# The causal masks of the row maxima: all of them added by VectorE

**Profiler page.** One profiled execution on the slowest core, in us unless ns is written; L12 is line 12 of the kernel. 1 busy time (PEld: TensorE's weight loads), 2 busy tenths in 40 slices (PEclk: granted clock), 3 DMA queues, 4 the chain that ended last, 5 costly groups with the idle time before them and its releaser, 6 DMA issues. The chain is left out here.

```text
span 719.3 us, 15740 instructions
## 1 busy us (share of the span) xinstructions
PE 585.8 (81%) x4104; PEld 411.9 (57%) x4105; DVE 520.4 (72%) x1552; ACT 424.9 (59%) x765; POOL 373.4 (52%) x580
## 2 busy tenths in 40 slices
PE   3778999999999999998665650489999999999900
PEld 2443555555555555554364550368888888888800
DVE  5967877888788888886058999846666666666597
ACT  2562888888888888887420543145555555555532
POOL 5120566666666666655336003356666666666325
PEclk9995999999999999999975555779999999999965
DMA  5100122222222222222397710011111111112185
GB/s 154 29 5 23 53 77 79 82 82 79 82 79 78 78 78 78 78 77 86 111 277 234 239 45 0 0 39 48 47 48 44 44 46 45 44 48 45 31 209 149
DMA packets 52935, 56.99 MB, mean 79 GB/s; under 512 B 8480, under 2 KB 34592, under 8 KB 52896
## 3 DMA queue, kind: packets, MB, share of 16 engines
q1 hardware_dynamic: 47216, 45.96, 22.6%
q0 software_dynamic: 4672, 9.45, 4.8%
q10 hardware_dynamic: 1008, 1.11, 0.6%
HBM read 25.04 MB, written 17.56 MB: 59 GB/s over the span
## 5 line engine op out<-in xcount | busy, mean ns | idle before, releaser
L448 DVE CUSTOM_DVE_ANT_0 b_unused<-b_max_ps,b_above 128x512 f32<-128x512 f32 (+2 forms) x384 | 186.0, 512 | 55.3 <-PE b_max_ps L482 50.1
L646 POOL TENSOR_SCALAR_AFFINE_SELECT b_probs<-b_probs 128x256 f32<-128x256 f32 (+1 forms) x320 | 109.3, 361 | 128.1 <-ACT b_probs L596 93.6
L596 ACT ACTIVATE b_probs<-b_ab_ps 128x1024 f32<-128x1024 f32 x128 | 131.1, 1027 | 24.9 <-PE b_ab_ps L510 22.6
L482 PE MATMUL b_max_ps<-k_bf,q_own 128*128 (+4 forms) x512 | 132.9, 316 | 8.6 <-DVE b_above_bf L455 4.4
L1230 POOL DMA_INDIRECT y_rows<-d_y,dst x72 | 70.9, 984 | 55.4 <-DVE d_y L1397 55.4
L510 PE MATMUL b_ab_ps<-q_pack,b_k_own 128*128 128x512 f32 (+2 forms) x384 | 97.0, 361 | 0.6 <-ACT b_probs L596 0.6
L540 PE MATMUL b_o_ps<-b_probs,v_aug 128*32 128x512 f32 (+3 forms) x1024 | 95.7, 448 | 1.2 <-POOL b_probs L646 1.1
L482 PEld LDWEIGHTS b_max_ps<-k_bf,q_own 128*128 128x128 bf16 x512 | 42.7, 99 | 86.7 <-DVE b_row_max L448 71.2
L1383 DVE TENSOR_TENSOR d_g<-d_silu,d_ps 128x512 f32<-128x512 f32 x72 | 49.5, 688 | 54.5 <-ACT d_silu L1331 33.7
L1224 POOL DMA_INDIRECT d_h<-h_rows,src x72 | 69.7, 968 | 34.9 <-issue 21.5
L510 PEld LDWEIGHTS b_ab_ps<-q_pack,b_k_own 128*128 128x128 f32 x384 | 69.2, 194 | 13.4 <-issue 2.2
(11 more groups left out here) (201 smaller groups left out, 1121.4 us busy)
## 6 DMA issues: line engine op xcount, KB each, us to landing
sums<-out_T SPq DMA_DIRECT2D x32, 256.0 KB, 2.0
k_pack<-k_hi SPq DMA_DIRECT2D x64, 64.0 KB, 2.0
q_pack<-q_hi SPq DMA_DIRECT2D x64, 64.0 KB
w_lo<-in_w_T SPq DMA_DIRECT2D x4, 1024.0 KB, 8.7
d_y_both<-y_rows SPq DMA_DIRECT2D x8, 512.0 KB, 7.2
a_x<-in_x SPq DMA_DIRECT2D x4, 512.0 KB, 7.9
q_own<-q_bf SPq DMA_DIRECT2D x128, 8.0 KB
k_pack<-k_lo SPq DMA_DIRECT2D x32, 64.0 KB, 1.9
```

The lines of the kernel that those rows point to most:

```text
L448: last = nc.vector.tensor_tensor_reduce(unused[:, at, c:c + n], max_ps[at][:, c:c + n], above[:, L - n:L], 1.0, -LOWEST, ALU.add, ALU.max, ...
L482: last = nc.tensor.matmul(bank[:, c:c + 128 * (i + 1)], q_own[:, gv, j, i * 128:(i + 1) * 128], k_bf[:, bass.ds(bv * L, 128 * (i + 1))], s ...
L596: nc.scalar.activation(probs[:, g % 2, j // 2, 1024 * (j % 2):1024 * (j % 2 + 1)], ab_ps[:, 1024 * (j % 2):1024 * (j % 2 + 1)], ACT.Exp, s ...
L646: nc.gpsimd.affine_select(out=p, in_=p, pattern=pattern, compare_op=ALU.is_ge, fill=0.0, base=0, channel_multiplier=-1).then_inc(masked, 1)
```

**Starting point.**

| what | before |
|---|---|
| median of 3 runs | 721.25 us (719.62 to 721.69) |
| the profiled execution | 721.05 us, span 719.3 us |
| TensorE matmul busy over the span | 585.8 us (81%) |
| VectorE / ScalarE / GpSimd busy | 520.4 / 424.9 / 373.4 us |
| 170 to 240 us (attention): TensorE / VectorE / ScalarE / GpSimd | 69.51 / 56.34 / 58.53 / 42.86 us of 70 |
| granted TensorE clock there | 1.00 |
| reductions of L442, 100 to 310 us | 48, so 24 units, 8.75 us each |
| products of L485, 100 to 310 us | 94 recorded, 18.0 us, mean 219 ns |
| first product of L482 held up by the cast of L455 | 4.4 us, once |

**Task.**

```python
qkv = x @ W_qkv + b_qkv
q, k, v = jnp.split(qkv, 3, axis=-1)      # each to (B, H, L, DK)
scores = jnp.einsum('bhqd,bhkd->bhqk', q, k) / np.sqrt(DK)
causal = jnp.tril(jnp.ones((Lx, Lx), dtype=bool))
scores = jnp.where(causal[None, None], scores, -jnp.inf)
attn = jax.nn.softmax(scores, axis=-1)
out = jnp.einsum('bhqk,bhkd->bhqd', attn, v)
```

**Change tried.** The products of TensorE with the mask are gone. The two 256 column blocks of fills 4 and 9 are reduced as the others are: by one instruction each that adds the mask and takes the maximum. The bf16 copies of the identity and of the mask go as well, and TensorE's wait for them at the start of attention.

```diff
             def maxima(v, par):
                 for f, parts in enumerate(FILLS):
                     dve.wait_ge(fill_done, v * NF + f + 1)
                     at = f % 2
-                    if masked_by_pe(parts):
-                        last = nc.vector.reduce_max(row_max[:, par, 1, parts[0][0]:parts[0][0] + 2],
-                                                    max_ps[at][:].rearrange("p (j n) -> p j n", j=2), AX.X)
-                    else:
-                        dve.sem_inc(filled, 1)
-                        for j, i, c in parts:
-                            n = 128 * (i + 1)
-                            last = nc.vector.tensor_tensor_reduce(...)
+                    dve.sem_inc(filled, 1)
+                    for j, i, c in parts:
+                        n = 128 * (i + 1)
+                        last = nc.vector.tensor_tensor_reduce(unused[:, at, c:c + n], max_ps[at][:, c:c + n], above[:, L - n:L], 1.0,
+                                                              -LOWEST, ALU.add, ALU.max, row_max[:, par, i, j:j + 1])
                     last.then_inc(red_done, 1)
 
-            nc.vector.tensor_copy(ident_bf[:], ident[:]).then_inc(const_cast, 1)
             nc.vector.memset(above[:, 0:L - 128], 0.0).then_inc(const_cast, 1)
             dve.wait_ge(const_in, 16)
-            nc.vector.tensor_copy(above_bf[:], above[:, L - 128:L]).then_inc(const_cast, 1)
-            dve.wait_ge(const_cast, 3)
+            dve.wait_ge(const_cast, 1)
...
         @block.tensor
         def _(pe):
-            pe.wait_ge(const_cast, 3)
...
                 for j, i, c in FILLS[f]:
-                    by_pe = masked_by_pe(FILLS[f])
                     last = nc.tensor.matmul(bank[:, c:c + 128 * (i + 1)], q_own[:, gv, j, i * 128:(i + 1) * 128],
-                                            k_bf[:, bass.ds(bv * L, 128 * (i + 1))], start=True, stop=not by_pe)
-                    if by_pe:
-                        last = nc.tensor.matmul(bank[:, c + 128 * i:c + 128 * (i + 1)], ident_bf[:], above_bf[:],
-                                                start=False, stop=True)
+                                            k_bf[:, bass.ds(bv * L, 128 * (i + 1))], start=True, stop=True)
                 last.then_inc(fill_done, 1)
```

More of the change, by code:

```diff
@@ L347, in attention_phase @@
         above, unused = sb("above", [128, L]), sb("unused", [128, 2, L])
-        ident_bf, above_bf = sb("ident_bf", [128, 128], BF16), sb("above_bf", [128, 128], BF16)
         ab_ps, c_ps, o_ps = pb("ab_ps", 2048), pb("c_ps", 512), pb("o_ps", 512)
@@ L388, in uses @@
             return b * 2 + g // 2 + 1
-        def masked_by_pe(parts):
-            return all(i == 1 for _, i, _ in parts)
         @block.sync
@@ L440, in maxima @@
                     at = f % 2
-                    if masked_by_pe(parts):
-                        last = nc.vector.reduce_max(row_max[:, par, 1, parts[0][0]:parts[0][0] + 2],
-                                                    max_ps[at][:].rearrange("p (j n) -> p j n", j=2), AX.X)
-                    else:
-                        dve.sem_inc(filled, 1)
-                        for j, i, c in parts:
-                            n = 128 * (i + 1)
-                            last = nc.vector.tensor_tensor_reduce(unused[:, at, c:c + n], max_ps[at][:, c:c + n], above[:, L - n:L], 1.0,
-                                                                  -LOWEST, ALU.add, ALU.max, row_max[:, par, i, j:j + 1])
+                    dve.sem_inc(filled, 1)
[3 more added lines that the diff above has]
+                                                              -LOWEST, ALU.add, ALU.max, row_max[:, par, i, j:j + 1])
                     last.then_inc(red_done, 1)
-            nc.vector.tensor_copy(ident_bf[:], ident[:]).then_inc(const_cast, 1)
             nc.vector.memset(above[:, 0:L - 128], 0.0).then_inc(const_cast, 1)
             dve.wait_ge(const_in, 16)
-            nc.vector.tensor_copy(above_bf[:], above[:, L - 128:L]).then_inc(const_cast, 1)
-            dve.wait_ge(const_cast, 3)
+            dve.wait_ge(const_cast, 1)
             maxima(0, 0)
```

**After the run.** Run time went down by 0.54%.

The kernel after the change takes 717.28 us (median of 12 runs, 713.87 to 720.96), the kernel before 720.76 us (median of 12, 719.31 to 724.02). The ratio is 0.9946 with a 95% interval of 0.9923 to 0.9969: 3.5 us less by the medians, 3.9 us by the ratio.

A forecast was written before the change was run, and what follows sets the result against it. The prediction took TensorE to bound the kernel. A saving of 3.8 us from the middle fill and at most about 1 us at the start of attention, with VectorE's extra work nearly free, gave 716.5 us (712.5 to 721.5).

The forecast's parts named there:

- The terms for the two places: Fills in mid-unit and at unit end: 0.12 us each, the first reaching the end (3.8 us over 32 units), the second mostly lost.
- the 1 us of the start: Start of attention: no cast of L455, saving at most about 1 us, since VectorE needs the same mask.
- TensorE gets back 0.06 us for each product: Four mask products per unit: 0.06 us each, 0.24 us per unit, 7.7 us over 32 units at the most.
- VectorE's two reductions cost what one did: Per fill: two 256 wide reductions take 0.70 us against 0.69 us, last result read some 0.08 us later; nearly free.
- The fill at the end of the unit gives nothing: Unit end: transposition of the maxima waits for ScalarE's exponentials of L601, so most of the 0.12 us is lost.
- Bound by TensorE, busy 99%: Causal attention: TensorE's matmuls fill 99% of every stretch between 100 and 310 us, tied closely to VectorE.
- The term of the middle fill: Mid-unit fill: matmuls behind it are held up by nothing else, so 0.12 us reaches the end, 3.8 us over 32 units.
- The way to a slower kernel: Last reduction's later end sets the transposes: 0.09 us twice per unit, 5.8 us, about 726 us; chance of slower 0.12.

**Why the prediction was right.**

The forecast was 716.5 us (712.5 to 721.5), from 721.25 us: 3.8 us less for the mask products in the middle of each unit, next to nothing for those at its end, nothing for VectorE's extra work, and up to about 1 us less at the start of attention. Measured were 717.28 us beside 720.76 us, 0.5% less. The terms for the two places held, with their reasons; VectorE's work has a small price, and the 1 us of the start isn't shown.

**The main cause.** TensorE's products with the mask stood in two places of a unit (one batch and four heads), and only one of them, the fill in the middle (fill 4), was on the path. Taking the two products away there makes TensorE's next product start 0.12 us sooner, and the whole unit is that much shorter. The period of a unit, from one negation of the maxima on ScalarE to the next, was 8.79 us before. With only the middle fill changed it was 8.67 us, and the kernel took 717.32 us beside 720.46 us (ratio 0.9964, 0.9946 to 0.9982); the full change gives 8.68 us. With only the fill at the end of the unit changed, it stayed at 8.80 us and the kernel took 720.33 us (ratio 1.0007, 0.9993 to 1.0021).

**TensorE gets back 0.06 us for each product, not the recorded 219 ns.** This held. In the trace after, two products fewer shorten the stretch from fill 4 to the next product from 0.44 to 0.32 us. Over the stretches between 100 and 310 us the granted clock was 1.00, the higher of the two levels, 2.4 GHz. The Trainium skill ("TensorE: Matmul & The Clock Gate", section "Wait — 56ns, not 53.3ns?") gives 55.6 ns from start to start of 128 columns at that level; the trace agrees with 0.06 us.

**VectorE's two reductions cost what one did.** This held nearly. Two of 256 columns start 0.34 us apart, and with the last read they take 0.77 us where the plain reduction took 0.69. Judged by mean durations (420 ns and 83 ns each, against 686 ns) they would have cost 0.3 us more per fill. When VectorE did the extra work while TensorE kept its own, the kernel took 721.29 us (ratio 1.0018, 1.0000 to 1.0036) with a period 0.04 us longer: a small price, but not the zero that was put into the sum. When the masks of these blocks were left out altogether, with the plain reduction kept, the period was 8.665 us against 8.683 us for the real change, which puts VectorE's part there at about 0.02 us per unit, well under 1 us in all. The Trainium skill ("VectorE: DVE Perf Modes", section "Two Vector instructions with no wait between them") counts an operation with an accumulator output as two instructions, the main one and a read. The trace shows this read, 83 ns each.

**The fill at the end of the unit gives nothing.** This held, and for the reason given: the transposition of the maxima waits for ScalarE's last exponentials. These end a chain without a pause on ScalarE that starts from the exact scores of the unit's last head, and TensorE makes those ahead of this fill. From those scores to the transposes it was 2.91 us before, 2.91 us with only this fill changed, and 2.91 us with the masks of these blocks left out altogether, so VectorE's work isn't what took the gain. With only this fill changed, the exponentials ended at 203.13 us and the transposes started at 203.18, while the time from the fill ahead of them to their start grew from 0.47 to 0.63 us: TensorE waits longer.

VectorE stands close behind ScalarE: its last reduction was done at 202.98 us there, 0.15 us ahead of the exponentials. With the last exponentials moved ahead of a copy and this fill changed as well, the transposes waited for the double reduction instead, and the period (8.73 us) was the same as with the move alone. I had expected the move alone to free 0.15 us or more. It freed 0.06 us, since the exponentials then waited for their scores, which TensorE makes behind this fill: 44 such waits between 100 and 310 us instead of 24. The whole kernel took 721.83 us beside 720.52 us even so, and why is open.

**"Bound by TensorE, busy 99%" was too simple.** The prediction started from TensorE's matmuls, which fill 99% of every stretch. But of the 8.79 us of a unit, 2.91 us didn't get shorter when TensorE had less to do in them, since they end in a wait for ScalarE. The busy share hides this wait: the fill ahead of the transposes is recorded for 0.39 us and so covers most of the 0.47 us from its start to theirs. The prediction allowed for this at the end of the unit, and so came out right.

**The start of attention was overrated.** Up to 1 us was booked for the cast that went. TensorE does start its first fill sooner (49.69 instead of 51.50 us), but VectorE can't reduce it before the mask has been loaded. Its first reduction began at 53.05 us instead of 52.07, since this load landed later in that execution:

```profile
53.05 0.69 DVE L439 CUSTOM_DVE_ANT_0 b_unused<-b_max_ps,b_above 128x512 f32<-128x512 f32 x1 [3.10 <-DMA b_above<-in_above]
```

In eight traces the first negated maxima came between 60.9 and 63.8 us, earliest in the kernel before, so a gain of some tenths there can't be seen. No run changed the start alone.

**The sum.** The forecast gain was 4.8 us; 3.5 us by the medians and 3.9 us by the ratio were measured, with an interval of 2.2 to 5.5 us, and 31 periods of 0.10 us make 3.1 us. The term of the middle fill, 3.8 us, is near all of these; the 1 us of the start, which no run shows, is most of the rest. The whole time alone couldn't have told 3.8 from 4.8 us. The way to a slower kernel, that the later end of the last reduction would set the transposes and add 0.09 us twice, did not come true, since ScalarE ends after it. It has some ground all the same: with the extra reductions and TensorE's products together the transposes came 0.04 us later per unit, most likely by this way. What the change gives beyond the middle fill alone isn't settled: the ratios, 0.9946 and 0.9964, have intervals that overlap, and by the period the middle fill alone is about 0.02 us per unit better (8.666 against 8.683 us).

**What to carry to other kernels.**

Price work on TensorE and on VectorE by the distance from one start to the next, not by the recorded duration: here 219 ns were worth 60, and two instructions of 420 ns cost about as much as one of 686. Then follow each place where the work stood to the next wait: two equal savings in one loop gave 0.12 us and nothing. Cut the loop at such a wait and time both parts: 5.87 us became 5.77, and 2.91 stayed. A repeated event in the trace is a far finer clock than the whole time: eight units told 8.79 from 8.68 us where the spans of the two profiled executions, 719.3 and 719.2 us, showed almost nothing.

**What the runs showed of the hardware that was not expected.**

A change of the order on ScalarE alone lengthened a wait for DMA from 0.3 to 14.4 us between 100 and 310 us, by delaying a store that stood ahead of other loads: the first of these loads was issued 1.19 us after the start of the transposes instead of 0.22. And a load that comes late once is worth a good part of such a change: in the execution profiled after, one wait of 2.0 us for the packed keys made one unit 10.2 us long instead of 8.7.
